# A fused recurrence and expert layer: three more down projections in rounded passes, and the casts of w1 later in the head

## The chip, the cores and the metric

The kernel runs on one core of one Trainium2 chip. A core has TensorE (PE, matrix multiplication, writes PSUM banks), VectorE (DVE), ScalarE (ACT), GpSimd (POOL) and SyncE (SP, here only DMA issue). Each engine works through its own list of instructions in order, and they meet at semaphores alone. The metric is the device time of one execution in microseconds (us).

## The reference

A small recurrence makes 32 steps over 32 sequences of width 128; its 1024 states (8 token tiles of 128) go through RMS normalisation and a mixture of 16 experts, of which each token uses its top 4. Cut to what matters here:

```python
h = tanh(x_t @ Wx + b + h @ Wh)                    # 32 steps, one after the other
xn = h * rsqrt(mean(h*h) + EPS) * norm_scale
vals, idx = top_k(xn @ wg + bg, 4); gates = softmax(vals)
a = minimum(up_a(xn), 7); b = clip(up_b(xn), -7, 7)          # xn @ w1 + b1, for every expert
s = a * sigmoid(1.702 * a) * (b + 1)
y = s @ w2 + b2                                             # the down projection
out = x + h + sum over experts of gate * y
```

All of it is in float32. A float32 product can be made in two ways on PE: directly, on float32 operands (slow passes), or as three passes on rounded operands, high x high, low x high and high x low, where an operand is split into its rounded half (`_hi`) and what is left over (`_lo`). The up projections all run as three passes, the down projections in part.

## The kernel before, in words

**Chunks and units.** The 8 token tiles form three chunks of 2, 2 and 4 tiles. The expert work is cut into 32 units of 512 columns: units 0 to 7 (chunk 0) and 8 to 15 (chunk 1) hold two experts on 256 tokens each, units 16 to 31 (chunk 2) one expert on 512 tokens. Unit 12 holds experts 8 and 9, unit 13 experts 10 and 11, unit 15 experts 14 and 15, unit 18 expert 2.

**Slots.** PE runs one slot per unit v: the up projection of v into `psA` (half a) and `psB` (half b), steps of the recurrence while there are any, and then the down projection of unit v - 6 (LAG). Before the up of v it waits until the DVE has finished `act` of unit v - 2. So the up of unit 18 and the down of unit 12 share slot 18, and the down of unit 13 stands in slot 19.

**From up to down.** ACT turns `psA` into a relu and a swish, DVE makes `lin` from `psB` and then `act` from both; the gate product `actg` = `act` x `gate_cols` is made on POOL for most units and on DVE for those in DVE_PRODUCT. A unit in SPLIT goes two steps further: ACT copies `actg` into `act_hi` (act_high), and POOL subtracts to make `act_lo` (act_low); both have their place five slots after the unit's up, by `split_slot`. PE's down of such a unit has three passes, and only the third needs `act_lo`. All other downs take `actg` and `w2_sb` as float32.

**The weights of the split downs.** `w2_high` (ACT) and `w2_low` (POOL) round w2 and subtract; the tables W2_HIGH and W2_LOW name the slot of each piece. Before, 8 experts in pieces of 2, 3 and 3 (128x256 and 128x384).

**POOL's list.** POOL does in slot v: `xn_low` (the low half of the normalised states), `power_rstd`, `power_expo` and `place_expo` of the routing, `w2_low`, the product of unit v - 3, `act_low`, and `add_residuals`. The routing of the last token pair (q = 3) has its rstd in slot 12, its expo in slot 13, its `xn_low` in slot 14 and its residual in slot 15. Up 16, the first of chunk 2, needs that `xn_low` for the third pass of its half a.

**The head.** The first eight steps of the recurrence run before any expert work: PE makes a step, ACT its tanh, and the next step needs that tanh. ACT also rounds w1 (`w1_high`, 16 casts, L526 in the profile), and the constant W1_AT says from which step on a cast stands behind the tanh.

Line numbers of the profile: up L913, direct down L957, split down L948, act_high L554, w2_high L562, w1_high L526, tanh L518, POOL product L461, act_low L470, w2_low L477, expo L422, xn_low L437, DVE product L818.

## Time and profile before

| | us |
|---|---|
| median of 3 runs | 106.09 |
| the three runs | 107.77, 105.43, 106.09 |
| the profiled execution, whole | 105.31 |
| its span in the profile | 103.2 |
| PE busy | 97.3 (94%) |
| DVE, ACT, POOL busy | 70.3, 69.2, 69.5 |

The profile shows one execution; 2.1 us of its time lie outside the span. Busy shares are averages over stages with different limits, so the stage around the change is read from the timeline, where each row has its start and its duration in us. A matmul's duration there includes the drain of the array; what it costs is the distance from its start to that of the next one.

### The profile page before, as it was taken

How to read it: one execution, taken by the hardware profiler on the slowest of the kernel's cores; microseconds unless marked ns; L12 is line 12 of the kernel's file. 1: busy time of each engine (PE TensorE's matmuls, PEld its weight loads, DVE VectorE, ACT ScalarE, POOL GpSimd, SP SyncE). 2: the span in 40 equal slices, each digit the busy share in tenths (PEclk: the TensorE clock that was granted, in tenths of full speed). 3: DMA queues.
4: the chain of work that ended last, by engine and by line, in shares of the span. 5: the costliest groups of instructions: out<-in, count | busy, mean ns of one | idle time of the engine just before them, and what ended most of it. 6: DMA issues, size and time to landing. Idle time of an engine off the chain costs nothing.

```text
span 103.2 us, 1795 instructions
## 1 busy us (share of the span) xinstructions
PE 97.3 (94%) x569; PEld 85.8 (83%) x569; DVE 70.3 (68%) x181; ACT 69.2 (67%) x162; POOL 69.5 (67%) x82
## 2 busy tenths in 40 slices
PE   6798999999999999999999899999999999999970
PEld 2487889998999799998999788888888888889950
DVE  0300458978859974897669987857886978878530
ACT  3336697999786894669767777556678679697000
POOL 6002546999485998099673999999659359859300
PEclk9999999999999999999999999999999999999999
DMA  2898950007970008940099300994010000000012
GB/s 51 204 380 268 404 202 1 0 10 162 341 308 11 0 6 214 403 202 3 16 264 392 154 0 22 314 357 176 0 51 3 6 0 0 0 0 0 0 51 51
DMA packets 5000, 12.97 MB, mean 126 GB/s; under 512 B 752, under 2 KB 1792, under 8 KB 4992
## 3 DMA queue, kind: packets, MB, share of 16 engines
q1 hardware_dynamic: 4672, 12.66, 36.2%
q10 hardware_dynamic: 320, 0.21, 0.7%
q8 instruction: 4, 0.07, 0.2%
q14 instruction: 4, 0.03, 0.1%
HBM read 12.28 MB, written 0.59 MB: 125 GB/s over the span
## 4 chain that ended last, share of the span: by engine, by line
PE 77%; DVE 10%; DMA 6%; ACT 3%; issue 1%; SPq 1%; DVEq 0%
PE psA L913 21%; PE psB L913 19%; PE psY L957 6%; DMA w_sb<-in_w 6%; PE psR L957 5%; PE psM L948 3%; PE psY L948 3%; DVE lin L789 2%; PE psX L858 2%; DVE act L812 2%; PE psR L858 2%; PE psY L858 2%; PE psM L969 2%; PE psY L969 2%; PE psM L957 2%; PE psM L867 1%
## 5 line engine op out<-in xcount | busy, mean ns | idle before, releaser
L789 DVE TENSOR_SCALAR lin<-psB,one_b1b 128x256 f32<-128x256 f32 (+1 forms) x48 | 25.9, 568 | 12.0 <-PE psB L913 11.9
L590 ACT ACTIVATE psA<-psA,lim_b1a 128x256 f32<-128x256 f32 (+1 forms) x48 | 23.9, 513 | 14.7 <-PE psA L913 14.5
L461 POOL TENSOR_TENSOR actg<-act,gate_cols 128x512 f32<-128x512 f32 x25 | 31.9, 1287 | 1.6 <-DMA gate_cols<-gate_rows 1.6
L602 ACT ACTIVATE psA<-psA,limit_col 128x512 f32<-128x512 f32 x32 | 21.1, 658 | 0.8
L913 PE MATMUL psA<-xn_hi,w_hi 128*128 128x256 f32 (+1 forms) x48 | 19.1, 399 | 0.4 <-DVE act L812 0.3
L812 DVE SCALAR_TENSOR_TENSOR act<-lin,psA 128x512 f32<-128x512 f32 x26 | 17.9, 687 | 1.8 <-DVE lin L789 1.1
L913 PE MATMUL psB<-xn_hi,w_hi 128*128 128x256 f32 (+1 forms) x48 | 16.1, 336 | 0.0
L913 PE MATMUL psB<-xn_lo,w_hi 128*128 128x256 f32 (+1 forms) x48 | 15.6, 324 | 0.0
L913 PE MATMUL psA<-xn_hi,w_lo 128*128 128x256 f32 (+1 forms) x48 | 15.6, 324 | 0.0
L913 PE MATMUL psB<-xn_hi,w_lo 128*128 128x256 f32 (+1 forms) x48 | 15.5, 324 | 0.0
L913 PE MATMUL psA<-xn_lo,w_hi 128*128 128x256 f32 (+1 forms) x48 | 15.3, 323 | 0.0
L470 POOL TENSOR_TENSOR act_lo<-actg,act_hi 128x512 fp32r<-128x512 f32 x8 | 10.2, 1292 | 6.1 <-ACT act_hi L554 6.1
L444 POOL TENSOR_TENSOR w_lo<-w_sb,w_hi 128x256 fp32r<-128x256 f32 x13 | 9.1, 744 | 6.4 <-ACT w_hi L526 6.4
L957 PE MATMUL psY<-actg,w_sb 128*128 128x256 f32 x40 | 11.1, 391 | 0.0
L422 POOL TENSOR_TENSOR expo<-euler,diff 128x6 f32<-128x6 f32 x4 | 5.3, 1326 | 7.8 <-DVE diff L691 7.8
L913 PEld LDWEIGHTS psA<-xn_hi,w_hi 128*128 128x128 f32 x48 | 9.4, 195 | 1.3 <-issue 1.0
L913 PEld LDWEIGHTS psB<-xn_hi,w_hi 128*128 128x128 f32 x48 | 9.4, 195 | 0.7
L913 PEld LDWEIGHTS psB<-xn_hi,w_lo 128*128 128x128 f32 x48 | 9.4, 195 | 0.7
L913 PEld LDWEIGHTS psB<-xn_lo,w_hi 128*128 128x128 f32 x48 | 9.4, 195 | 0.7
L913 PEld LDWEIGHTS psA<-xn_lo,w_hi 128*128 128x128 f32 x48 | 9.2, 194 | 0.7
L913 PEld LDWEIGHTS psA<-xn_hi,w_lo 128*128 128x128 f32 x48 | 9.4, 196 | 0.3
L957 PE MATMUL psR<-actg,w_sb 128*128 128x256 f32 x32 | 8.2, 379 | 0.0
(113 smaller groups left out, 177.0 us busy)
## 6 DMA issues: line engine op xcount, KB each, us to landing
gate_cols<-gate_rows SPq DMA_DIRECT2D x16, 512.0 KB, 5.7
w_sb<-in_w SPq DMA_DIRECT2D x4, 512.0 KB, 7.8
w_sb<-in_w SPq DMA_DIRECT2D x4, 256.0 KB, 9.1
out<-yT SPq DMA_DIRECT2D x3, 128.0 KB, 1.7
wx_x_sb<-in_wx_x SPq DMA_DIRECT2D x1, 320.0 KB, 6.2
wx_x_sb<-in_wx_x SPq DMA_DIRECT2D x2, 128.0 KB, 2.7
small_h<-in_small ACTq DMA_DIRECT2D x1, 105.0 KB, 2.8
gate_rows<-gT SPq DMA_DIRECT2D x4, 16.0 KB, 1.4
```

The source lines that it names most:

```text
L422: nc.gpsimd.tensor_tensor(expo[:, tq, 1:K], euler[:, :, :], diff[:, tq, 1:K], ALU.pow).then_inc(pool_chain, 1)
L444: nc.gpsimd.tensor_tensor(w1_lo[:, pe_, a, :], w1_sb[:, pe_, a, :], w1_hi[:, pe_, a, :].bitcast(F32), ALU.subtract).then_inc(w1_half_ready, 1)
L461: nc.gpsimd.tensor_tensor(by_pair(actg[:, u % SUM_DEPTH, w]), by_pair(act[:, u % ACT_DEPTH, w]), gate_block(u, w), ALU.mult).then_inc(actg ...
L470: nc.gpsimd.tensor_tensor(act_lo[:, i % SPLIT_DEPTH, :], actg[:, u % SUM_DEPTH, :], act_hi[:, i % SPLIT_DEPTH, :].bitcast(F32), ALU.subtra ...
L590: last = nc.scalar.activation(psA[u % 2][:, o], psA[u % 2][:, o], ACT.Relu, scale=-1.0, bias=lim_b1a[:, e0 + k:e0 + k + 1])
L602: nc.scalar.activation(psA[u % 2][:, 0:w], psA[u % 2][:, 0:w], ACT.Gelu_apprx_sigmoid, scale=-1.0, bias=limit_col[:, :]).then_inc(swish_do ...
L789: last = nc.vector.tensor_scalar(lin[:, v % 2, o], psB[v % 2][:, o], one_b1b[:, e0 + k:e0 + k + 1], LIMIT + 1.0, ALU.add, ALU.min)
L812: nc.vector.scalar_tensor_tensor(to, lin[:, v % 2, 0:w], 1.0 - LIMIT, psA[v % 2][:, 0:w], ALU.max, ALU.mult).then_inc(act_done, 1)
L858: nc.tensor.matmul(step_psum(t), wh_sb, hT[:, t * N:(t + 1) * N], start=False, stop=True, skip_group_check=True).then_inc(step_mm, 1)
L913: last = nc.tensor.matmul(bank[:, part(c, k)], w[:, e0 + k, a, :], x_part[:, cols(c)], start=((k, m) in first), stop=((k, m) in end))
L948: last = nc.tensor.matmul(y, w[:, i, :], x_part[:, i % SPLIT_DEPTH, o], start=False, stop=False)
L957: last = nc.tensor.matmul(y, w2_sb[:, e0 + k, :], actg[:, u % SUM_DEPTH, a], start=False, stop=(e0 + k == E - 1))
```

## The change

Units 12, 13 and 15 join SPLIT, so their downs run as three passes on `act_hi`, `act_lo`, `w2_hi` and `w2_lo`. All 16 experts' w2 are split, in four pieces of four experts (128x512); the order is experts 8 to 11, 12 to 15, 0 to 3, 4 to 7, on ACT in slots 8, 12, 13 and 14, on POOL in slots 13, 13, 15 and 16, and on POOL they now stand ahead of the expo of their slot. The product of unit 12 moves from POOL to DVE, by way of the bank `psX`, and the last transposes of the gates into `psX` wait for it. In the head the casts of w1 begin three steps later on ACT, the subtractions on POOL stand behind the two rstd, and the rest of x is loaded ahead of w1. The output tile shares the memory of `xn`.

```diff
--- before.py
+++ after.py
@@ -58,14 +58,15 @@
 
 
     FIRST = UNIT0[NC - 1]
-    SPLIT = [u for u in range(FIRST + 2, NU - 4) if u % 4]
-    SPLIT_RUNS = [[u for u in SPLIT if u // 4 == k] for k in sorted({u // 4 for u in SPLIT})]
-    W2_HIGH, W2_LOW = [13, 14, 17], [16, 17, 18]
+    SPLIT = [FIRST - 4, FIRST - 3, FIRST - 1] + [u for u in range(FIRST + 2, NU - 4) if u % 4]
+    W2_ORDER = [2, 3, 0, 1]
+    W2_HIGH, W2_LOW = [8, 12, 13, 14], [13, 13, 15, 16]
+    EW = E // len(W2_ORDER)
     SPLIT_DEPTH = 3
-    DVE_PRODUCT = list(range(FIRST + 4, NU, 2))
+    DVE_PRODUCT = [FIRST - 4] + list(range(FIRST + 4, NU, 2))
 
     STEP_SLOTS = 2
-    W1_AT = 2
+    W1_AT = TL + 1
     HEAD = TL * CHUNKS[0]
     STATS = [None] + [(TL * 2 * (q + 1) - 1 - HEAD) // STEP_SLOTS + 1 for q in range(1, NQ)]
     RSTD = [None] + [v + 1 for v in STATS[1:]]
@@ -150,9 +151,9 @@
         actg = sb("actg", [P, SUM_DEPTH, W])
         act_hi = sb("act_hi", [P, SPLIT_DEPTH, W], F32R)
         act_lo = sb("act_lo", [P, SPLIT_DEPTH, W], F32R)
-        w2_hi = sb("w2_hi", [P, len(SPLIT), H], F32R)
-        w2_lo = sb("w2_lo", [P, len(SPLIT), H], F32R)
-        yT = sb("yT", [P, NT * P])
+        w2_hi = sb("w2_hi", [P, E, H], F32R)
+        w2_lo = sb("w2_lo", [P, E, H], F32R)
+        yT = xn
 
         psA = [pb("psA0"), pb("psA1")]
         psB = [pb("psB0"), pb("psB1")]
@@ -263,11 +264,9 @@
             h = W // 2
             return [slice(0, h), slice(h, W)] if u == NU - 1 else [slice(0, width(u))]
 
-        def w2_run(i):
-
-            run = SPLIT_RUNS[i]
-            k = SPLIT.index(run[0])
-            return slice(k, k + len(run)), slice(run[0] - FIRST, run[-1] + 1 - FIRST)
+        def w2_part(i):
+
+            return slice(W2_ORDER[i] * EW, (W2_ORDER[i] + 1) * EW)
 
         def split_slot(u):
 
@@ -346,11 +345,10 @@
         def _(sp):
             sp.dma_start(wx_x_sb[:, 0:H + P], wx_x[:, 0:H + P]).then_inc(wx_x0_loaded, 16)
             sp.dma_start(wx_x_sb[:, H + P:H + 3 * P], wx_x[:, H + P:H + 3 * P]).then_inc(x1_loaded, 16)
+            sp.dma_start(wx_x_sb[:, H + 3 * P:], wx_x[:, H + 3 * P:]).then_inc(x_loaded, 16)
             for g in range(NG):
                 ge = slice(g * EG, (g + 1) * EG)
                 sp.dma_start(w1_sb[:, ge, :, :], w1[:, ge, :, :]).then_inc(w1_loaded[g], 16)
-                if g == 0:
-                    sp.dma_start(wx_x_sb[:, H + 3 * P:], wx_x[:, H + 3 * P:]).then_inc(x_loaded, 16)
                 if g == 1:
                     sp.dma_start(bg_sb[:, :], bg.partition_broadcast(P)).then_inc(bg_loaded, 16)
             for g in range(NG):
@@ -472,16 +470,15 @@
 
             def w2_low(i):
 
-                to, es = w2_run(i)
+                es = w2_part(i)
                 pool.wait_ge(w2_hi_ready, i + 1)
-                nc.gpsimd.tensor_tensor(w2_lo[:, to, :], w2_sb[:, es, :], w2_hi[:, to, :].bitcast(F32),
+                nc.gpsimd.tensor_tensor(w2_lo[:, es, :], w2_sb[:, es, :], w2_hi[:, es, :].bitcast(F32),
                                         ALU.subtract).then_inc(w2_lo_ready, 1)
 
-            w1_low(0, 1)
             power_rstd(0)
-            w1_low(1, 1)
             power_rstd(1)
-            w1_low(2, 1)
+            for p in range(W1_SHARED):
+                w1_low(p, 1)
             power_expo(0)
             place_expo(0)
             for p in range(W1_SHARED, NP):
@@ -492,11 +489,11 @@
                     xn_low(pair_group(q))
                 for q in at(STATS, v):
                     power_rstd(pair_group(q))
+                for i in at(W2_LOW, v):
+                    w2_low(i)
                 for q in at(RSTD, v):
                     power_expo(q)
                     place_expo(q)
-                for i in at(W2_LOW, v):
-                    w2_low(i)
                 if v >= POOL_LAG and v - POOL_LAG not in DVE_PRODUCT:
                     gate_product(v - POOL_LAG)
                 for u in SPLIT:
@@ -556,10 +553,10 @@
 
             def w2_high(i):
 
-                to, es = w2_run(i)
+                es = w2_part(i)
                 for g in range(NG):
                     acte.wait_ge(w2_loaded[g], 16)
-                nc.scalar.activation(w2_hi[:, to, :], w2_sb[:, es, :], ACT.Copy).then_inc(w2_hi_ready, 1)
+                nc.scalar.activation(w2_hi[:, es, :], w2_sb[:, es, :], ACT.Copy).then_inc(w2_hi_ready, 1)
 
             acte.wait_ge(small_loaded, 16)
             for t in range(HEAD):
@@ -568,10 +565,10 @@
                     square(0)
                 elif t == HEAD - 1:
                     square(1)
-                elif W1_AT <= t:
-                    w1_high(t - W1_AT - (t > TL))
+                elif t >= W1_AT:
+                    w1_high(t - W1_AT)
             acte.wait_ge(consts_ready, 1)
-            for k in range(HEAD - W1_AT - 2, 2 * NP):
+            for k in range(HEAD - 1 - W1_AT, 2 * NP):
                 w1_high(k)
             for u in range(NU):
                 c, e0, r = unit(u)
@@ -805,6 +802,7 @@
                     w = width(v)
                     if v in DVE_PRODUCT:
                         to = psX[:, 0:w]
+                        dve.wait_ge(gS_ready, NQ if v > LAST_T else NQ - 1)
                     else:
                         to = act[:, v % ACT_DEPTH, 0:w]
                         if v >= ACT_DEPTH and v - ACT_DEPTH not in DVE_PRODUCT:
@@ -893,6 +891,8 @@
                 pe.wait_ge(scale_done, q + 1)
                 if q:
                     pe.wait_ge(gS_ready, q)
+                if q == NQ - 1:
+                    pe.wait_ge(actg_dve, 1)
                 for k, j in enumerate(pair_tiles(q)):
                     last = nc.tensor.transpose(psX[0:GR, k * P:(k + 1) * P], gates_w[:, j, 0:GR], ident[:, :])
                 last.then_inc(gates_mm, 1)
@@ -937,15 +937,18 @@
 
                 if u in SPLIT:
                     i = SPLIT.index(u)
-                    pe.wait_ge(w2_lo_ready, [u in run for run in SPLIT_RUNS].index(True) + 1)
+                    pe.wait_ge(w2_lo_ready, W2_ORDER.index(e0 // EW) + 1)
                     passes = ((w2_hi, act_hi), (w2_lo, act_hi), (w2_hi, act_lo))
                     for m, (w, x_part) in enumerate(passes):
                         if m == 2:
                             pe.wait_ge(act_lo_ready, i + 1)
                         else:
                             pe.wait_ge(act_hi_ready, i + 1)
-                        for o, y in y_parts(c):
-                            last = nc.tensor.matmul(y, w[:, i, :], x_part[:, i % SPLIT_DEPTH, o], start=False, stop=False)
+                        for k in range(r):
+                            for o, y in y_parts(c):
+                                a = part(c, k) if r > 1 else o
+                                last = nc.tensor.matmul(y, w[:, e0 + k, :], x_part[:, i % SPLIT_DEPTH, a], start=False,
+                                                        stop=(m == 2 and e0 + k == E - 1))
                     last.then_inc(y_mm, 1)
                     return
                 wait_product(pe, u)
```

**Order on POOL, slots 12 to 17.** POOL from the product of unit 9 on (`actg` are products, `w2_lo` the pieces of w2, `expo` and `hot` the routing of the last pair, `wx_x_sb` its residual). Before:

```order
43 L461 TENSOR_TENSOR actg<-act,gate_cols 128x512
44 L422 TENSOR_TENSOR expo<-euler,diff 128x2x3
45 L430 TENSOR_TENSOR hot<-hot,expo 128x128
46 L461 TENSOR_TENSOR actg<-act,gate_cols 128x512
47 L437 TENSOR_TENSOR xn_lo<-xn,xn_hi 128x256
48 L461 TENSOR_TENSOR actg<-act,gate_cols 128x512 x2
49 L451 TENSOR_TENSOR wx_x_sb<-wx_x_sb,small_h 128x256
50 L477 TENSOR_TENSOR w2_lo<-w2_sb,w2_hi 128x256
51 L461 TENSOR_TENSOR actg<-act,gate_cols 128x512
52 L477 TENSOR_TENSOR w2_lo<-w2_sb,w2_hi 128x384
53 L461 TENSOR_TENSOR actg<-act,gate_cols 128x512
```

The same stretch in the changed kernel, from the product of unit 9 to the low half of unit 12:

```order
40 L459 TENSOR_TENSOR actg<-act,gate_cols 128x512
41 L475 TENSOR_TENSOR w2_lo<-w2_sb,w2_hi 128x512 x2
42 L420 TENSOR_TENSOR expo<-euler,diff 128x2x3
43 L428 TENSOR_TENSOR hot<-hot,expo 128x128
44 L459 TENSOR_TENSOR actg<-act,gate_cols 128x512
45 L435 TENSOR_TENSOR xn_lo<-xn,xn_hi 128x256
46 L459 TENSOR_TENSOR actg<-act,gate_cols 128x512
47 L475 TENSOR_TENSOR w2_lo<-w2_sb,w2_hi 128x512
48 L449 TENSOR_TENSOR wx_x_sb<-wx_x_sb,small_h 128x256
49 L475 TENSOR_TENSOR w2_lo<-w2_sb,w2_hi 128x512
50 L459 TENSOR_TENSOR actg<-act,gate_cols 128x512 x2
51 L468 TENSOR_TENSOR act_lo<-actg,act_hi 128x512
```

Two pieces of w2 moved ahead of the expo, two more stand behind the product of unit 11, the product of unit 12 is gone, and a new `act_lo` follows the products of units 13 and 14.

**Order on PE, end of slot 18.** The half b of up 18, the down of unit 12 and the first pass of up 19, with the semaphores that each waits for. Before:

```order
304 L913 MATMUL psB0<-xn_hi,w1_hi 128x512 [waits lin_done]
305 L913 MATMUL psB0<-xn_hi,w1_lo 128x512
306 L913 MATMUL psB0<-xn_lo,w1_hi 128x512
307 L957 MATMUL psR<-actg,w2_sb 128x256 [waits actg_done]
308 L957 MATMUL psR<-actg,w2_sb 128x256
309 L913 MATMUL psA1<-xn_hi,w1_hi 128x512 [waits act_done]
```

The same place in the changed kernel:

```order
306 L913 MATMUL psB0<-xn_lo,w1_hi 128x512
307 L950 MATMUL psR<-act_hi,w2_hi 128x256 [waits act_hi_ready,w2_lo_ready]
308 L950 MATMUL psR<-act_hi,w2_hi 128x256
309 L950 MATMUL psR<-act_hi,w2_lo 128x256 [waits act_hi_ready]
310 L950 MATMUL psR<-act_hi,w2_lo 128x256
311 L950 MATMUL psR<-act_lo,w2_hi 128x256 [waits act_lo_ready]
312 L950 MATMUL psR<-act_lo,w2_hi 128x256
313 L913 MATMUL psA1<-xn_hi,w1_hi 128x512 [waits act_done]
```

Two direct matmuls became six rounded ones, and the fifth waits for POOL's `act_lo`, with up 19 behind it.

## Rows read from the trace of the kernel before

**Rows 1.** The page's first part: busy us, share of the span, instructions.
```profile
PE 97.3 (94%) x569; PEld 85.8 (83%) x569; DVE 70.3 (68%) x181; ACT 69.2 (67%) x162; POOL 69.5 (67%) x82
```
**Rows 2.** Busy time by engine, 59 to 74 us: stretch, length, busy (instructions), clock, DMA.
```profile
59.00:74.00 15.00, 14.72 (x68) 12.34 (x68) 11.81 (x20) 9.61 (x18) 14.85 (x14) 1.00 0.42 150
```
**Rows 3.** Timeline, PE: start, us, engine, line, output<-inputs, count; direct and split downs.
```profile
65.48 1.03 PE L957 MATMUL psR<-actg,w_sb 128*128 128x256 f32 x4
66.16 0.58 PE L913 MATMUL psA<-xn_hi,w_hi 128*128 128x512 f32 x1
...
67.72 1.03 PE L957 MATMUL psR<-actg,w_sb 128*128 128x256 f32 x4
68.40 0.58 PE L913 MATMUL psA<-xn_hi,w_hi 128*128 128x512 f32 x1
...
79.19 0.28 PE L948 MATMUL psY<-act_hi,w_hi 128*128 128x256 f32 x1
...
79.66 0.28 PE L948 MATMUL psY<-act_lo,w_hi 128*128 128x256 f32 x1
...
79.90 0.40 PE L913 MATMUL psA<-xn_hi,w_hi 128*128 128x512 f32 x1
...
81.99 0.40 PE L913 MATMUL psA<-xn_hi,w_hi 128*128 128x512 f32 x1
```
**Rows 4.** Timeline, the head, PE and ACT; in brackets the idle time before.
```profile
6.92 0.63 PE L858 MATMUL psY<-small_h 128*128 128x32 f32 x2
7.50 0.42 ACT L526 ACTIVATE w_hi<-w_sb 128x256 fp32r<-128x256 f32 x1 [0.63 <-DMA w_sb<-in_w]
7.82 0.27 ACT L518 ACTIVATE small_h<-psY,small_h 128x32 f32<-128x32 f32 x1
...
8.15 0.64 PE L858 MATMUL psX<-small_h 128*128 128x32 f32 x2 [0.59 <-ACT small_h L518]
...
8.82 0.29 ACT L518 ACTIVATE small_h<-psX,small_h 128x32 f32<-128x32 f32 x1 [0.43 <-PE psX L858]
```
**Rows 5.** Timeline, POOL.
```profile
52.44 1.29 POOL L461 TENSOR_TENSOR actg<-act,gate_cols 128x512 f32<-128x512 f32 x1
55.72 1.32 POOL L422 TENSOR_TENSOR expo<-euler,diff 128x6 f32<-128x6 f32 x1 [1.99 <-DVE diff L691]
...
57.48 1.28 POOL L461 TENSOR_TENSOR actg<-act,gate_cols 128x512 f32<-128x512 f32 x1
...
59.40 2.53 POOL L461 TENSOR_TENSOR actg<-act,gate_cols 128x512 f32<-128x512 f32 x2
...
62.48 0.74 POOL L477 TENSOR_TENSOR w_lo<-w_sb,w_hi 128x256 fp32r<-128x256 f32 x1
...
64.42 1.01 POOL L477 TENSOR_TENSOR w_lo<-w_sb,w_hi 128x384 fp32r<-128x384 f32 x1
...
67.59 6.25 POOL L461 TENSOR_TENSOR actg<-act,gate_cols 128x512 f32<-128x512 f32 x5
...
78.43 1.30 POOL L470 TENSOR_TENSOR act_lo<-actg,act_hi 128x512 fp32r<-128x512 f32 x1
```
**Rows 6.** Timeline, PE, the first up of chunk 2.
```profile
59.28 0.47 PE L913 MATMUL psA<-xn_hi,w_hi 128*128 128x512 f32 x1 [0.28 <-DVE act L812]
...
59.83 0.40 PE L913 MATMUL psA<-xn_lo,w_hi 128*128 128x512 f32 x1
```
**Rows 7.** Timeline, DVE: the half b of unit 13, and a product on DVE.
```profile
53.27 0.87 DVE L789 TENSOR_SCALAR lin<-psB,one_b1b 128x256 f32<-128x256 f32 x2 [0.86 <-PE psB L913]
...
71.68 0.69 DVE L818 TENSOR_TENSOR actg<-psX,gate_cols 128x512 f32<-128x512 f32 x1
```
**Rows 8.** The chain that ended last: start, us, work; ups of units 0 and 1.
```profile
15.04 1.62 PE psA L913 x6
...
16.93 1.44 PE psB L913 x6
...
19.44 0.79 PE psB L913 x6
```

## The prediction

> **What bounds the kernel now.** I read the page's busy times first: PE is busy for 94% of the span, the other engines for about two thirds [rows 1]. That makes PE the bound on average and says nothing yet of the stage that the change touches. So I took the busy times of that stage next: from 59 to 74 us PE works for 14.72 of 15.00 us and POOL for 14.85, while ACT works for 9.61 [rows 2]. The reader should see two full engines there. PE is full because it is the bound. POOL is full because it is behind: its list was held up earlier, when it stood idle for 1.99 us ahead of the expo at 55.72 [rows 5], and it then works without a gap. Its delay costs nothing before, since a direct down in slot 18 needs a product that POOL made in slot 16. Then I read the timelines: what a down costs PE [rows 3], the spacing of POOL's instructions [rows 5], the entry into chunk 2 [rows 6], the head [rows 4].
>
> **Gain: three downs.** A slot of chunk 2 with a direct down lasts from up to up 68.40 - 66.16 = 2.24 us, one with a split down 81.99 - 79.90 = 2.09 [rows 3]. So a down that is split saves 0.15, and three save 0.45, if nothing waits. The six new matmuls have the 256 columns of the old split ones, so I take the same spacing. If they cost as much as direct ones, the 0.45 is zero.
>
> **Gain: the head.** ACT waited 0.63 for w1, cast until 7.92, and the tanh of the fourth step stood behind that: it began at 7.82, 0.90 after its step on PE at 6.92. The undisturbed one began 8.82 - 8.15 = 0.67 after its step [rows 4]. So 0.23 goes. The ends are 0.1 and 0.23: the work that then starts earlier runs at first at a low speed [rows 8], where time gained is worth half. I take 0.15. The casts now run after the head, but half a of unit 0 needs only the first; the last of x is loaded earlier, so that its use, which comes earlier too, finds it.
>
> **Costs that I set to nothing.** The product of unit 12 takes 0.69 on DVE and falls into the 0.86 for which DVE waits for PE ahead of the `lin` of unit 13 [rows 7]; without that gap it would delay `act` of unit 13 by 0.7. ACT gets three copies `act_hi`, at most 0.84 each (twice the 128x256 cast's 0.42 [rows 4]), in a stage where it idles for 5.39 of 15 us [rows 2]; of these the copy of unit 13 waits for POOL's product of unit 13, and the relu and swish of unit 18 queue behind it, but PE wants their result for up 20 only, after the waits told below. The last transposes of the gates wait for a product done some seven us before.
>
> **Cost: POOL's list.** This is the term that decides. A 128x512 instruction of POOL costs 6.25 / 5 = 1.25 in a row of its kind, and an `act_lo` ends 1.30 after its start [rows 5]. The new pieces of w2 are 128x512 subtractions of the same types as `act_lo`, so I take 1.25 for them. They cost at least 1.01, what the 128x384 piece took, and at most 1.30 [rows 5]. Replayed from the product of unit 9, which is held by the routing and not by POOL (all times in those of the trace before):
> - product 9 from 52.44, so POOL is free at 53.69. Two pieces of w2: 56.19. The expo begins there and not at 55.72.
> - expo and hot take 57.48 - 55.72 = 1.76: 57.95. Product 10 and `xn_low` take 59.40 - 57.48 = 1.92: 59.87 [rows 5].
> - product 11: 61.12. Third piece of w2: 62.37. The residual, 62.48 - 59.40 - 2.50 = 0.58: 62.95. Fourth piece: 64.20. Products 13 and 14: 66.70.
> - `act_lo` of unit 12 then ends at 68.00; product 15 begins at 67.95, and `act_lo` of unit 13 ends at 70.50.
>
> Now PE. `xn_low` ends at about 59.9 and its pass of up 16 began at 59.83 [rows 6]; with the hand-over I set PE 0.12 late from there. The third pass stands 79.66 - 79.19 = 0.47 after the start of a split down [rows 3]. The down of unit 12 began at 65.48, so its third pass would run at 65.48 + 0.47 + 0.12 = 66.07, and its `act_lo` comes at 68.00: **PE stands for 1.93 us**. Nothing can pass it: up 19 is behind. With the 0.24 of the last pass (79.90 - 79.66) up 19 starts at 68.24 and not at 66.16, 2.08 late. The third pass of unit 13's down is then due at 67.72 + 2.08 + 0.47 = 70.27, and waits 0.23 for 70.50. Up 20 starts at 70.74 and not at 68.40, 2.34 late; in this the gains of units 12 and 13 are contained. For unit 15 POOL is in time: products 16 and 17 and its `act_lo` end at 70.45 + 2.50 + 1.30 = 74.25, while PE wants it at 67.72 + 2 x 2.24 + 2.34 + 0.47 = 75.01. That down gives its 0.15. Two hand-overs from POOL to PE add some 0.06 each (from the end of the tanh at 8.09 to the step at 8.15 [rows 4]). From slot 22 on all is as before, and PE, the bound, gets nothing back.
>
> **The clock.** Six matmuls of an up take 1.62 and 1.44 at first and 0.79 later [rows 8]: 0.24 to 0.27 and 0.13 for 256 columns, about what 1.2 and 2.4 GHz make of them. PE had worked in short pieces with gaps before the slow ones, and without gaps before the fast ones. The granted clock reads 1.00 in the stage of the change [rows 2], and PE has no stop of two microseconds after its speed rose. So the rows can't exclude that a stop of 1.93 brings the low level back; I take none, since PE has worked without a gap for long before it. The Trainium skill (TensorE: Matmul & The Clock Gate, Part 1) has it that the array's clock is at the low level by default, that work releases it, and that idleness brings it back. By that rule taken strictly the sum would be the rival with the clock below; no run here shows it.
>
> **The sum.** 2.34 - 0.15 - 0.15 + 0.12 = 2.16, on the profiled execution's 105.31: 107.47. That execution is 0.12 under the lowest of the three runs and 0.78 under their median; I add the 0.12 and **predict 107.6 us**. With the pieces of w2 at 1.01 all of POOL's times come 0.96 earlier: 106.5. With every one of POOL's 128x512 instructions 0.05 dearer (1.30), eleven up to the second `act_lo`: 108.1; a median drawn up like that of the runs before reaches 108.3.
>
> **Rivals.**
> - *POOL is in time* (the other side: a little faster). The place is the third pass of unit 12's down, and the point is `act_lo` done by 66.07. That asks POOL for 14.31 us of work in 12.38: its nine 128x512 instructions would have to cost 1.04 each. For it: the four pieces of w2 have no row of their own size, the product of unit 12 has left the list, and two pieces use POOL's idle 1.99. Against it: the pieces at 1.01 alone recover half, and the products and `act_lo` have rows. It gives 105.31 - 0.45 - 0.15 = 104.7.
> - *The clock falls in the stop.* Then ups after it run as the first two half ups did [rows 8]; as long a slow stretch costs (1.62 - 0.79) + (1.44 - 0.79) = 1.5: 109.1. For it: the stop is longer than any gap of PE after its speed rose. Against it: it is short beside the work around it, and PE runs four of the six matmuls ahead of it.
> - *The three passes are no cheaper.* Beside the waits the splits of units 12 and 13 don't matter, since POOL sets when they end; only unit 15's 0.15 is lost: 107.8, in the range of the likeliest.
> - *Half a wait*: what POOL does is as in the sum, but something holds PE as well (the expo, `act` of unit 14), or lets POOL begin earlier; about 106.
>
> **How the numbers follow.** Forecast with the third rival 0.70 (106.5 to 108.3), POOL in time 0.08, clock 0.14, half a wait 0.08. The range leaves out the first rival and the edges: 105.6 to 109.2. A measurement of this kernel can tell about 2% from no change, that is 2.1 us, and the sum of 2.16 lies on that line. Of the 0.70 I give 0.37 to slower and 0.33 to the same; the clock is slower; POOL in time is the same, but for 0.02 faster; half a wait the same. Faster 0.02, same 0.47, slower 0.51.
>
> **What the profile after would show.** Right, if PE waits for `act_lo` once for about 1.9 us and once for about 0.2, in the downs of units 12 and 13 and not of 15; if POOL has no gap from the rstd of the last pair to the `act_lo` of unit 15, and its expo begins about 0.5 later against PE; if slots from 22 on last as before; if the tanh of the fourth step begins about 0.67 after its step. Wrong, if pieces of w2 take much under 1.2 on POOL, if PE reaches slot 18 late for another reason, or if ups after the stop take 1.4 for six matmuls.

## The result, and the profile after

The changed kernel takes **108.4 us** (median of ten executions, 107.94 to 109.22), the kernel before 106.53 in the same measurement: a ratio of 1.0225, 95% interval 1.017 to 1.0279. So the change costs time, but whether 2% of it, the line between "slower" and "the same" in the prediction, the interval leaves open. Some executions are slower as a whole; ratios and their intervals leave them out, medians do not. The forecast was 107.6 in 105.6 to 109.2. The profiled execution took 107.9 with a span of 106.1, where that of before took 105.31 with 103.2.

In the kernel after, L950 is a split down, L960 a direct one, L913 an up; on POOL L475 is a piece of w2's low half, L468 `act_low`, L459 a gate product, L442 a low half of w1, L420 the expo; on DVE L674 is `logits`, L810 `act`. First the page's busy times, as in [rows 1], and what PE waited for (total us, times, longest):

```profile
PE 97.7 (92%) x575; PEld 85.8 (81%) x575; DVE 72.5 (68%) x182; ACT 71.6 (67%) x166; POOL 74.3 (70%) x85
```
```profile
PE psR L950 <- POOL act_lo L468: 1.4, 1, 1.4
PE psA L913 <- DVE act L810: 1.4, 1, 1.4
```

PE is still the bound on average, and 2 points less busy. Two waits of 1.4 us are new. I had forecast the first alone; the second was 0.28 before [rows 6]. The stretch of [rows 2] says the same, by engine (busy us of PE, PEld, DVE, ACT, POOL, granted clock, DMA share, GB/s):

```profile
59.00:74.00 15.00, 12.05 (x59) 9.77 (x58) 10.12 (x19) 9.86 (x18) 15.00 (x14) 1.00 0.42 150
```

PE works for 12.05 of 15 us where it had worked for 14.72. The timeline of PE after shows where it stands: start, us, line, and in brackets the idle time before.

```profile
60.61 0.47 PE L913 MATMUL psA<-xn_hi,w_hi 128*128 128x512 f32 x1 [1.36 <-DVE act L810]
...
65.20 0.58 PE L913 MATMUL psA<-xn_hi,w_hi 128*128 128x512 f32 x1
...
67.02 0.40 PE L950 MATMUL psR<-act_hi,w_lo 128*128 128x256 f32 x2
68.86 0.50 PE L950 MATMUL psR<-act_lo,w_hi 128*128 128x256 f32 x2 [1.44 <-POOL act_lo L468]
69.20 0.40 PE L913 MATMUL psA<-xn_hi,w_hi 128*128 128x512 f32 x1
69.43 0.39 PE L913 MATMUL psA<-xn_hi,w_lo 128*128 128x512 f32 x1
...
70.80 0.40 PE L950 MATMUL psR<-act_hi,w_lo 128*128 128x256 f32 x2
71.35 0.50 PE L950 MATMUL psR<-act_lo,w_hi 128*128 128x256 f32 x2
```

Up 16 starts at 60.61, 1.33 after its place in [rows 6]. The third pass of unit 12's down would have come one pass (0.23) after the second, at 67.25, and starts at 68.86: PE stands (does nothing) for 1.61. That of unit 13 is due at 71.03 and starts at 71.35: 0.32. Why POOL is late, and why DVE is, stand in their timelines. POOL first:

```profile
53.92 2.52 POOL L475 TENSOR_TENSOR w_lo<-w_sb,w_hi 128x512 fp32r<-128x512 f32 x2
57.05 1.33 POOL L420 TENSOR_TENSOR expo<-euler,diff 128x6 f32<-128x6 f32 x1 [0.60 <-DVE diff L688]
...
61.97 1.27 POOL L475 TENSOR_TENSOR w_lo<-w_sb,w_hi 128x512 fp32r<-128x512 f32 x1
...
63.81 1.28 POOL L475 TENSOR_TENSOR w_lo<-w_sb,w_hi 128x512 fp32r<-128x512 f32 x1
65.04 2.54 POOL L459 TENSOR_TENSOR actg<-act,gate_cols 128x512 f32<-128x512 f32 x2
67.53 1.27 POOL L468 TENSOR_TENSOR act_lo<-actg,act_hi 128x512 fp32r<-128x512 f32 x1
```

The list is the one of the prediction, with pieces of 1.23 to 1.24 from start to start, but for one thing: the expo doesn't follow the two pieces. POOL is done at 56.44 and idles for 0.60, because DVE's `diff` is late. The DVE rows:

```profile
52.68 0.69 DVE L816 TENSOR_TENSOR actg<-psX,gate_cols 128x512 f32<-128x512 f32 x1
53.50 0.88 DVE L786 TENSOR_SCALAR lin<-psB,one_b1b 128x256 f32<-128x256 f32 x2
...
55.02 1.47 DVE L674 SCALAR_TENSOR_TENSOR logits<-raw,rstd,bg_sb 128x16 f32<-128x16 f32 x2
...
56.80 0.17 DVE L688 TENSOR_TENSOR diff<-top 128x8 f32<-128x8 f32 x1
...
59.78 0.69 DVE L810 SCALAR_TENSOR_TENSOR act<-lin,psA 128x512 f32<-128x512 f32 x1
```

The same two `logits` in the kernel before, where POOL idles beside them:

```profile
54.78 0.37 DVE L677 SCALAR_TENSOR_TENSOR logits<-raw,rstd,bg_sb 128x16 f32<-128x16 f32 x2
```

Two `logits` instructions of 16 columns take 1.47 us in the changed kernel, and 0.37 beside an idle POOL. Apart, the first, at the very end of POOL's first piece, takes 0.23 and the second 1.32: it starts at 55.16, when POOL's second piece starts, and ends at 56.48, when that has ended. Behind it in DVE's list are `diff`, the sum of the gates (which needs POOL's `hot`, and that the expo) and `act` of unit 14, on which up 16 waits. In the head the same happens in small, beside the three low halves of w1:

```profile
13.78 2.15 POOL L442 TENSOR_TENSOR w_lo<-w_sb,w_hi 128x256 fp32r<-128x256 f32 x3
...
15.26 0.84 DVE L674 SCALAR_TENSOR_TENSOR logits<-raw,rstd,bg_sb 128x16 f32<-128x16 f32 x2
```
```profile
14.87 0.55 PE L913 MATMUL psA<-xn_hi,w_hi 128*128 128x256 f32 x1
...
20.26 0.41 PE L856 MATMUL psR<-small_h 128*128 128x32 f32 x2
20.72 0.36 PE L913 MATMUL psA<-xn_hi,w_hi 128*128 128x256 f32 x1
```

Up 0 starts 0.17 earlier than in [rows 8], but up 2 at 20.72 where the trace of before has it at 20.43.

**The theory** that the experiments test: POOL's added subtractions read SBUF, and while one runs, an instruction of DVE that reads two operands from SBUF (`logits`: `raw` and `bg_sb`) stands still. So the changed kernel has three separate costs: POOL's list ahead of `act_lo`, as forecast; up 16; and the head. The rival: DVE's delay is only a matter of the order in POOL's queue, or a consequence of POOL's work being too much.

### The profile page after: what moved, and what is told of

The parts are those of the page before. It is cut to its first block, busy times and chain, and to the rows that moved or that the text cites. A ratio compares the mean times of both kernels' runs of the same rounds, so it can differ in the third digit from the quotient of the medians.

```text
span 106.1 us, 1826 instructions
## 1 busy us (share of the span) xinstructions
PE 97.7 (92%) x575; PEld 85.8 (81%) x575; DVE 72.5 (68%) x182; ACT 71.6 (67%) x166; POOL 74.3 (70%) x85
## 4 chain that ended last, share of the span: by engine, by line
PE 70%; POOL 10%; DVE 8%; issue 5%; DMA 3%; ACT 3%; POOLq 0%; DVEq 0%; ACTq 0%
PE psA L913 18%; PE psB L913 16%; PE psY L960 6%; POOL actg L459 4%; PE psY L856 3%; PE psM L950 3%; PE psY L950 3%; DMA wx_x_sb<-in_wx_x 3%; POOL act_lo L468 2%; PE psR L856 2%; PE psX L856 2%; PE psY L848 2%; PE psM L972 2%; DVE lin L786 2%; PE psY L972 2%
## 5 line engine op out<-in xcount | busy, mean ns | idle before, releaser
L459 POOL TENSOR_TENSOR actg<-act,gate_cols 128x512 f32<-128x512 f32 x24 | 30.7, 1290 | 1.5 <-DMA gate_cols<-gate_rows 1.5
L913 PE MATMUL psA<-xn_hi,w_hi 128*128 128x256 f32 (+1 forms) x48 | 18.6, 387 | 1.5 <-DVE act L810 1.4
L810 DVE SCALAR_TENSOR_TENSOR act<-lin,psA 128x512 f32<-128x512 f32 x25 | 17.2, 686 | 1.9 <-DVE lin L786 0.7
L468 POOL TENSOR_TENSOR act_lo<-actg,act_hi 128x512 fp32r<-128x512 f32 x11 | 14.1, 1290 | 5.4 <-ACT act_hi L551 5.4
L913 PE MATMUL psB<-xn_hi,w_hi 128*128 128x256 f32 (+1 forms) x48 | 16.1, 336 | 0.0
L913 PE MATMUL psA<-xn_hi,w_lo 128*128 128x256 f32 (+1 forms) x48 | 15.6, 325 | 0.0
L913 PE MATMUL psB<-xn_lo,w_hi 128*128 128x256 f32 (+1 forms) x48 | 15.5, 324 | 0.0
L913 PE MATMUL psB<-xn_hi,w_lo 128*128 128x256 f32 (+1 forms) x48 | 15.5, 324 | 0.0
L913 PE MATMUL psA<-xn_lo,w_hi 128*128 128x256 f32 (+1 forms) x48 | 15.3, 323 | 0.0
L412 POOL TENSOR_TENSOR rstd<-meansq,neg_half 128x2 f32<-128x2 f32 (+1 forms) x5 | 3.5, 695 | 11.6 <-DVE meansq L634 10.0
L913 PEld LDWEIGHTS psA<-xn_hi,w_hi 128*128 128x128 f32 x48 | 9.4, 195 | 2.5 <-issue 2.1
L960 PE MATMUL psY<-actg,w_sb 128*128 128x256 f32 x40 | 11.1, 391 | 0.0
L913 PEld LDWEIGHTS psB<-xn_hi,w_hi 128*128 128x128 f32 x48 | 9.4, 195 | 0.7
L913 PEld LDWEIGHTS psB<-xn_hi,w_lo 128*128 128x128 f32 x48 | 9.4, 196 | 0.7
L913 PEld LDWEIGHTS psB<-xn_lo,w_hi 128*128 128x128 f32 x48 | 9.4, 195 | 0.7
L913 PEld LDWEIGHTS psA<-xn_lo,w_hi 128*128 128x128 f32 x48 | 9.2, 194 | 0.7
L913 PEld LDWEIGHTS psA<-xn_hi,w_lo 128*128 128x128 f32 x48 | 9.4, 196 | 0.2
L442 POOL TENSOR_TENSOR w_lo<-w_sb,w_hi 128x256 fp32r<-128x256 f32 x13 | 9.1, 742 | 0.0
L420 POOL TENSOR_TENSOR expo<-euler,diff 128x6 f32<-128x6 f32 x4 | 5.3, 1327 | 5.4 <-DVE diff L688 5.4
## 6 DMA issues: line engine op xcount, KB each, us to landing
small_h<-in_small ACTq DMA_DIRECT2D x1, 105.0 KB, 2.8
```

The source lines that it names most:

```text
L420: nc.gpsimd.tensor_tensor(expo[:, tq, 1:K], euler[:, :, :], diff[:, tq, 1:K], ALU.pow).then_inc(pool_chain, 1)
L442: nc.gpsimd.tensor_tensor(w1_lo[:, pe_, a, :], w1_sb[:, pe_, a, :], w1_hi[:, pe_, a, :].bitcast(F32), ALU.subtract).then_inc(w1_half_ready, 1)
L459: nc.gpsimd.tensor_tensor(by_pair(actg[:, u % SUM_DEPTH, w]), by_pair(act[:, u % ACT_DEPTH, w]), gate_block(u, w), ALU.mult).then_inc(actg ...
L468: nc.gpsimd.tensor_tensor(act_lo[:, i % SPLIT_DEPTH, :], actg[:, u % SUM_DEPTH, :], act_hi[:, i % SPLIT_DEPTH, :].bitcast(F32), ALU.subtra ...
L810: nc.vector.scalar_tensor_tensor(to, lin[:, v % 2, 0:w], 1.0 - LIMIT, psA[v % 2][:, 0:w], ALU.max, ALU.mult).then_inc(act_done, 1)
L913: last = nc.tensor.matmul(bank[:, part(c, k)], w[:, e0 + k, a, :], x_part[:, cols(c)], start=((k, m) in first), stop=((k, m) in end))
```

## The experiments

**1 and 2. The two waits apart.** Each kernel moves two of the four pieces of w2. The first takes the late two out of POOL's list before `act_lo`; the second takes the two from ahead of the third expo (and ScalarE's cast of one of them to an earlier slot).

```diff
-    W2_HIGH, W2_LOW = [8, 12, 13, 14], [13, 13, 15, 16]
+    W2_HIGH, W2_LOW = [8, 12, 13, 14], [13, 13, 21, 22]     # late
+    W2_HIGH, W2_LOW = [8, 9, 13, 14], [9, 11, 15, 16]       # early
```

> The changed kernel with only the third and fourth piece of w2 moved on GpSimd, from slots 15 and 16 to 21 and 22, behind the low halves of units 12, 13 and 15. Theory A (two causes: GpSimd's list is late for the third passes, and VectorE's logits of the last pair stand still while GpSimd works on the second piece of w2): PE's waits for act_lo (1.44 and about 0.3) go, the two logits keep their 1.47 and PE's wait of 1.36 ahead of up 16 stays; about 106.1 us profiled against 107.9. Theory B (GpSimd's list alone: everything comes from the 5 us of w2 on it): with half of that work moved, the wait ahead of up 16 shrinks too; about 105.4.

> The changed kernel with only the first two pieces of w2 moved, on ScalarE to slots 8 and 9 and on GpSimd to slots 9 and 11, away from the expo of the last pair. Theory A: the two logits take 0.37 again and the wait ahead of up 16 falls from 1.36 to about 0.3, but GpSimd then idles ahead of the expo as it did before, its act_lo of unit 12 comes no earlier than 67.7 in the times of the kernel before, and PE waits about 1.5 for it and 0.2 for unit 13; about 107.2. Theory B: GpSimd's list is shorter by two pieces in the stage, so the wait for act_lo goes; about 105.3.

Measured: 106.28 (ratio to the kernel before 1.0011, 0.9954 to 1.0067) and 106.97 (1.016, 1.0114 to 1.0205). In the first PE waits 1.4 us on DVE's `act`, as in the row shown above, and no longer on `act_lo`. What PE waits for in the second:

```profile
PE psR L950 <- POOL act_lo L468: 1.5, 1, 1.5
PE psA L913 <- DVE act L810: 0.3, 1, 0.3
```

Each edit takes away one wait and leaves the other: there are two causes. What each is worth is best read in the traces from up 2 to up 23, which leaves the head out: 57.62 us in the changed kernel (20.72 to 78.34), 55.49 in the first (21.35 to 76.84), 56.56 in the second (20.70 to 77.26). That is 2.13 and 1.06; with all four pieces moved (run 12 below) it is 54.49 (20.72 to 75.21), 3.13 less, so the two add up. In the whole time only the first gain is clear: the second's interval overlaps that of the changed kernel (1.017 to 1.0279), which was timed in another round.

**3 and 4. POOL's work alone, reading or only writing.** The kernel before, with work of POOL that nobody needs ahead of the third expo: a subtraction that reads w2, or two memsets. The edits, shortened:

```diff
                 for q in at(RSTD, v):
+                    # in slot 13, first kernel:
+                    nc.gpsimd.tensor_tensor(scratch, w2_sb[0:8], w2_sb[0:8], ALU.subtract)      # 128x1024
+                    # in slot 13, second kernel:
+                    nc.gpsimd.memset(scratch, 0.0); nc.gpsimd.memset(yT, 0.0)                   # 128x1100, 128x1024
                     power_expo(q)
```

> The kernel before, with one operation more: a tensor_tensor of 128x1024 on POOL (1.25 us per 512 columns in the traces so far, so some 2.5 us), that reads w2 and writes a buffer that nobody reads, issued in slot 13 ahead of the third expo, where the changed kernel has its two pieces of w2's low half. Nothing else of the change. Theory A (an operation of DVE with two inputs in SBUF is held until POOL's running tensor_tensor ends): the two logits near 53 to 55 us take over 1 us together where they took 0.37, the matmul of up 16 waits 1 to 1.5 us on DVE's act, and the time is 106.1 to 106.8 against some 105.4 of a run like the profiled one of before. Rival B (only POOL's own queue: expo issued behind the extra work): the logits keep 0.37, expo starts later by what the extra work sticks out past its input, and POOL has no idle time ahead of expo.

> The kernel before, with two memsets on POOL in the same place (slot 13, ahead of the third expo), 128x1100 and 128x1024, into buffers that nobody needs then: POOL is streaming but reads nothing. If what holds DVE's logits is POOL's reading of SBUF, the logits keep 0.37 us for two and the time is that of before, some 105.4. If any streaming on POOL holds them, the logits take over 1 us where a memset runs beside them and up 16 waits as in the changed kernel, some 106.3.

One execution each: 105.57 and 106.12. These two times tell nothing, as the head differs between executions by more (below); the traces decide. The subtraction, on POOL, DVE and PE:

```profile
53.37 1.90 POOL L499 TENSOR_TENSOR scratch<-w_sb 128x1024 f32<-128x1024 f32 x1
...
54.46 0.98 DVE L683 SCALAR_TENSOR_TENSOR logits<-raw,rstd,bg_sb 128x16 f32<-128x16 f32 x2
...
59.57 0.47 PE L919 MATMUL psA<-xn_hi,w_hi 128*128 128x512 f32 x1 [0.89 <-DVE act L818]
```

The memsets:

```profile
54.48 1.02 POOL L497 MEMSET scratch<- 128x1100 f32 x1
55.43 0.96 POOL L498 MEMSET yT<- 128x1024 f32 x1
...
55.59 0.37 DVE L681 SCALAR_TENSOR_TENSOR logits<-raw,rstd,bg_sb 128x16 f32<-128x16 f32 x2
...
60.10 0.47 PE L917 MATMUL psA<-xn_hi,w_hi 128*128 128x512 f32 x1 [0.28 <-DVE act L816]
```

The subtraction ends at 55.27, and `logits`, issued at 54.46, is held until then: 0.61 more than 0.37, and up 16 waits 0.89, 0.61 more than 0.28. (I had said over 1 us: the subtraction took 1.90, not the 2.5 of two products.) Beside a memset `logits` keeps 0.37 and up 16 its 0.28. So it is POOL's reading that holds DVE here, until the end of the instruction that runs, and PE pays all of it.

The Trainium skill (SBUF — State Buffer, section Who interferes with whom) states this rule: a DVE instruction with two SBUF inputs contends with a GpSimd instruction that reads SBUF and not with one that only writes it; it calls the ports that the two share an exclusive lock, and lets the order of issue decide who is blocked. The traces agree for these instructions, with 1.32 and 0.98 against 0.37. They do not for every POOL instruction that reads SBUF: in the changed kernel DVE's `hot`, also with two operands in SBUF, runs inside POOL's expo (57.05 to 58.38) and is not held until its end:

```profile
57.51 0.29 DVE L701 TENSOR_TENSOR hot<-iota_e,top_f 128x128 f32<-128x128 f32 x1
```

It takes 0.29, as `xn_lo` of the same 128x128 on DVE does beside an idle POOL (at 12.61). The expo reads 6 columns, the pieces 512; which property decides was not tested.

**5. The order of slot 13 as it was.** The changed kernel with expo and hot ahead of the two pieces.

```diff
-                for i in at(W2_LOW, v):
-                    w2_low(i)
                 for q in at(RSTD, v):
                     power_expo(q)
                     place_expo(q)
+                for i in at(W2_LOW, v):
+                    w2_low(i)
```

> The changed kernel with the two lines of slot 13 in the order that they had before: expo and hot first, the two pieces of w2 behind them. Theory A, by the replay with the traced durations: the logits take 0.37 again and expo begins near 55.9, but the 1.2 us that POOL then idles ahead of it are lost for the pieces; xn_low ends near 62.1 and up 16's pass that reads it stands about 2 us, act_lo of unit 12 ends near 70.2 where it ended at 68.8: about 1.3 us slower than the changed kernel, 109.2 to 109.8. Rival (the pieces ahead of expo in POOL's queue were the whole loss at up 16): about 1.1 us faster than the changed kernel, 106.8 to 107.3.

Measured: 109.5 (ratio 1.0341, 1.0275 to 1.0407). From up 2 to up 23 its trace takes 58.87 (21.32 to 80.19), 1.25 more than the changed kernel, where the replay had 1.3. Its rows on POOL and PE:

```profile
56.43 1.32 POOL L420 TENSOR_TENSOR expo<-euler,diff 128x6 f32<-128x6 f32 x1 [2.00 <-DVE diff L688]
...
58.20 2.52 POOL L475 TENSOR_TENSOR w_lo<-w_sb,w_hi 128x512 fp32r<-128x512 f32 x2
...
60.00 0.47 PE L913 MATMUL psA<-xn_hi,w_hi 128*128 128x512 f32 x1 [0.28 <-DVE act L810]
...
62.68 0.50 PE L913 MATMUL psA<-xn_lo,w_hi 128*128 128x512 f32 x1 [1.98 <-POOL xn_lo L435]
```

Up 16 waits no more than before (0.28) at its start, and then 1.98 in its third matmul for `xn_lo`, which stands behind the pieces. The two idle microseconds of POOL ahead of the expo were worth using; what cost was that DVE has to read two operands in them.

**6 to 9. The head.** The head's part alone in the kernel before, once as in the change, once with one low half of w1 moved back between the two rstd; and this mended order in the changed kernel, twice.

```diff
             power_rstd(0)
+            w1_low(0, 1)                    # the mended order
             power_rstd(1)
-            for p in range(W1_SHARED):
+            for p in range(1, W1_SHARED):
                 w1_low(p, 1)
```

> The kernel before with the head's part of the change alone: the casts of w1 begin a step later, the last part of x is loaded ahead of w1, and POOL's three low halves of w1 are issued together behind both rstd. Theory A (the low halves hold the logits on DVE): the first logits take some 0.7 us as in the changed kernel, up 0 starts 0.15 to 0.2 earlier and up 2 some 0.25 later than in before where TensorE's clock doubles at the same place; time 105.6 to 106.1 for a median of before of 105.9, so no difference that can be told. Rival (the head gains as forecast, -0.15, and something else in the changed kernel made the 0.24): all ups 0.15 earlier.

> The same, with one of POOL's three low halves of w1 moved back between the two rstd, so that POOL is idle when the logits are made. Theory A with the reading that the run of the mended head lost its gain because TensorE's clock doubled some 1.8 us later in that execution (its 256-column matmuls stood 0.21 us apart until 19.9 us, those of the changed kernel until 18.0): in an execution where the clock doubles near 18.1 us, up 2 starts at 20.1 to 20.3 against 20.43 before, and the median is 0.1 to 0.3 below that of before. Rival (the mended order itself delays up 2): the clock doubles near 18.1 and up 2 still starts after 20.7.

> The changed kernel with only GpSimd's head mended: its first subtraction of w1 stands between the two rstd, so that three in a row no longer run beside VectorE's first logits. Theory A: those two logits take 0.37 and not 0.84, up 2 starts 0.3 to 0.4 earlier, and the kernel gains about 0.4: 107.5. Rival (up 2 is late because the casts of w1 on ScalarE end later): logits fall, but up 2 and the time don't move: 107.9.

> The changed kernel with one of POOL's low halves of w1 moved back between the two rstd, run a second time. Theory A (its first four runs of 108.2 to 109.5 all had TensorE's clock doubling late, as the profiled one, which costs 0.7): among more executions some lie at 107.2 to 107.6, and a trace in which the clock doubles near 18.1 us has up 2 at 20.1 to 20.4. Rival (the mended order gains nothing in the changed kernel): no execution under 107.7, whatever the clock.

Measured: the head's part alone 105.47 (ratio 1.0003, 0.9956 to 1.005). Its trace repeats the loss without the rest of the change: two `logits` take 0.85, and from up 0 to up 2 it takes 5.85 (14.69 to 20.54), as the changed kernel does (14.87 to 20.72), where the kernel before takes 5.39 (15.04 to 20.43). Mended, 105.84: the median is not under that of before (105.16), as was expected, a **miss**, and the ratio 0.9969 (0.9917 to 1.0022) holds the expected 0.1 to 0.3 and holds none. The mended order in the changed kernel: 108.3 (1.031, 1.0217 to 1.0403) the first time, where 107.5 was expected, a **miss**; 107.62 (1.0215, 1.0168 to 1.0262) the second time, five of six executions between 106.86 and 108.03. Beside the changed kernel's 1.0225 neither shows a gain in time. The trace of the mended head alone:

```profile
15.18 0.37 DVE L676 SCALAR_TENSOR_TENSOR logits<-raw,rstd,bg_sb 128x16 f32<-128x16 f32 x2
...
20.44 0.31 PE L857 MATMUL psR<-small_h 128*128 128x32 f32 x2
20.58 0.36 PE L912 MATMUL psA<-xn_hi,w_hi 128*128 128x256 f32 x1
```

`logits` is back at 0.37, and up 2 starts 0.14 after the step before it, where the changed kernel needs 0.46: that part of the theory holds. It starts at 20.58 and not at the expected 20.1 to 20.3, since TensorE's clock rose inside half a of up 1 here, which took 1.25 (18.18 to 19.43) where the changed kernel takes 0.93. The first run of the mended order in the changed kernel lost its gain elsewhere; its PE rows, with those of the changed kernel behind them:

```profile
18.29 0.56 PE L914 MATMUL psA<-xn_hi,w_hi 128*128 128x256 f32 x1
...
19.50 0.41 PE L914 MATMUL psA<-xn_lo,w_hi 128*128 128x256 f32 x1
...
19.91 0.38 PE L914 MATMUL psB<-xn_hi,w_hi 128*128 128x256 f32 x1
```
```profile
18.17 0.37 PE L913 MATMUL psA<-xn_hi,w_hi 128*128 128x256 f32 x1
...
19.10 0.36 PE L913 MATMUL psB<-xn_hi,w_hi 128*128 128x256 f32 x1
```

Half a of up 1 took 1.62 (18.29 to 19.91) and not 0.93 (18.17 to 19.10): its matmuls of 256 columns stand 0.21 us apart, the level of 1.2 GHz, and the step to 0.12, the level of 2.4 GHz, came only behind it. That is 0.69 lost, after PE work that is the same to 0.02 us up to 18.0. Which level a spacing is, the second run's trace shows: its granted clock is 0.50 from 14 to 16 us, where such matmuls stand 0.21 apart (14.39, 14.60), and 1.00 from 18 to 20, where they stand 0.12 apart (18.64, 18.76). In the changed kernel's trace and in the first run's the granted clock reads 1.00 in the head at either spacing, so there the spacing alone tells the level. In the second run's trace the step came inside half a of up 1. So the miss of the first profiled execution is this; that its three other executions (108.22 to 109.47) had it too was not traced. The mended order is not needed for a late step: run 5, with the changed kernel's own head and PE work that is the same to 0.01 us up to 18.0, has half a of up 1 in 1.71 (18.27 to 19.98), and the memset kernel, with the head of before, in 1.71 too (18.34 to 20.05). Whether the mended order makes it likelier stays open.

**10 to 12. A version without the waits.** All four pieces in slots where nobody waits for them, with the mended head (run twice) and with the head of before.

```diff
-    W2_HIGH, W2_LOW = [8, 12, 13, 14], [13, 13, 15, 16]
+    W2_HIGH, W2_LOW = [8, 9, 13, 14], [9, 11, 21, 22]
```

> The changed kernel with all three: the first two pieces of w2 on GpSimd in slots 9 and 11, the other two in slots 21 and 22, and the head as in the run before. Theory A: no long logits, no wait for act_lo, a wait of about 0.3 ahead of up 16; the head's 0.17 and three times 0.15 remain as a gain: 104.7, a ratio of 0.994 to the kernel before. Theory B or another cause (the split downs themselves cost PE time): no faster than before, 105.3 or more.

> The version of the third run again (all four pieces of w2's low half in slots 9, 11, 21 and 22, one of w1's low halves moved back between the two rstd), for a sharper interval and a second trace. Theory A: no wait on act_lo, up 16 waits 0.3 as in before, the three split downs give about 0.17 each and the head about 0.1 to 0.3: 0.6 to 0.8 us under before, ratio 0.992 to 0.995. Rival (the 0.9923 of the first time was the spread of the runs): 0.998 to 1.003.

> The same places for the pieces of w2, with the head as in the kernel before (casts from the third step, the last of x behind the first w1, POOL's three low halves spread between the rstd). Theory A: the three split downs give 0.5 us, nothing else differs from before: ratio about 0.995, and the difference to the version with the mended head, 0.1 to 0.3, is what the head's part is worth once it doesn't hold the logits. Rival (all of the gain of that version is in its head): no faster than before.

Measured: 105.26 and 105.16 with the mended head (ratios 0.9923, 0.987 to 0.9976, and 0.9857, 0.9785 to 0.9928), 105.0 with the old head (0.9931, 0.9886 to 0.9975). All three intervals lie below 1, so all are faster than the kernel before (by about 1%) and than the changed one, and no interval parts the two heads. In the trace of the one with the old head PE neither waits for `act_lo` nor more than 0.3 for `act`, and the third pass follows the second:

```profile
64.17 0.58 PE L915 MATMUL psA<-xn_hi,w_hi 128*128 128x512 f32 x1
...
65.98 0.40 PE L952 MATMUL psR<-act_hi,w_lo 128*128 128x256 f32 x2
66.22 0.40 PE L952 MATMUL psR<-act_lo,w_hi 128*128 128x256 f32 x2
...
75.21 0.58 PE L915 MATMUL psA<-xn_hi,w_hi 128*128 128x512 f32 x1
```

From up 18 to up 23 it takes 75.21 - 64.17 = 11.04; the trace of before takes 75.36 - 63.90 = 11.46. Three split downs are thus worth 0.42. The first matmul of an up behind a split down lasts until the next starts 0.23 later, behind a direct one 0.42 (65.20 to 65.62 in the changed kernel): most of the gain lies in the slot after the split.

## Why the prediction came out as it did, step by step

The time lies in the range, 0.8 above the forecast, and the largest forecast term is there. But two steps missed, by 1.36 us together (up 16 by 0.97, the head by 0.39), and that the sum is only 0.82 off is luck: other terms came 0.54 smaller together. The base moved as well: the prediction counted from 105.43, and the kernel before has its median at 106.53 in the same measurement, so from median to median the change costs 1.87, from profiled execution to profiled execution 2.59. Lateness against the trace of before, at up 23, where the two kernels part no further (the row of before, then that of the changed kernel):

```profile
75.36 0.58 PE L913 MATMUL psA<-xn_hi,w_hi 128*128 128x512 f32 x1
```
```profile
78.34 0.58 PE L913 MATMUL psA<-xn_hi,w_hi 128*128 128x512 f32 x1
```

| term | forecast | measured |
|---|---|---|
| head (up 2) | -0.15 | +0.29 (+0.24 from up 15 on) |
| up 16 | +0.12 | 1.33 - 0.24 = +1.09 |
| third pass of unit 12 stands | 1.93 | 1.61 |
| third pass of unit 13 stands | 0.23 | 0.32 |
| split downs, hand-overs, restarts | +0.03 | -0.28 (the rest) |
| sum | 2.16 | 78.34 - 75.36 = 2.98 |

- **POOL's list: right.** Pieces of 1.24 where 1.25 was taken, and from the start of the expo to the end of unit 12's `act_lo` 68.80 - 57.05 = 11.75 where the replay had 68.00 - 56.19 = 11.81. Unit 15 was in time, as said. PE stands 0.32 less than forecast since PE came 1.18 later (67.25, not 66.07) and POOL 0.80; the hand-over from POOL to PE, 0.06 (68.80 to 68.86), is in the 1.61 and was another term of the forecast.
- **"The expo begins there": wrong.** The replay let the expo follow the pieces at 56.19, taking its input for ready as in [rows 5]. The input itself was late, by POOL's pieces. This is the step that failed, and with it the 0.12 at up 16, which measured 1.09. The costs set to nothing looked at what DVE gained as work, not at what of DVE's work runs beside POOL's new work. The trace of before has such a case near its end: of two DVE products `actg` of 128x256, `act` by `gate_cols`, both in SBUF, the first runs beside a POOL product that ends at 96.35 and takes 0.70 (from 95.93), the second, alone, 0.41.
- **The head: wrong in sign.** The mechanism that I named is there: the tanh of the fourth step begins 0.68 after its step (7.65 - 6.97, forecast 0.67), up 0 0.17 earlier (forecast 0.15). The loss behind it, 0.46 at up 2, has the same cause as at up 16, and the forecast had no term for it: the low halves of w1 moved to where `logits` runs.
- **Product of unit 12 on DVE: right.** It took 0.69 from 52.68, and `lin` followed at 53.50, 0.23 after its place in [rows 7], which is the head's delay.
- **Split downs: right in size, put in the wrong place.** 0.42 for three (forecast 0.45). I had let those of units 12 and 13 vanish in the waits; as the gain lies in the up after the down, most of it remained, less some 0.10 for each third pass that starts after a stop (0.34 from 68.86 to 69.20, not 0.24).
- **The clock in the stop: didn't fall.** Behind the stop of 1.61 us the matmuls of 512 columns stand 0.23 apart (69.20, 69.43), as before it, at a granted clock of 1.00. Behind the stop of 1.98 in run 5, longer than the 1.93 of the forecast, they stand 0.23 apart too (63.01, 63.24). The Trainium skill (TensorE: Matmul & The Clock Gate, Part 1) has it that idleness brings the low level back. That stops of these lengths are enough for it, the strict reading on which the prediction's rival stood, the traces do not bear out.
- **The other rivals.** POOL in time is refuted by the wait for `act_lo`. Half a wait named `act` of unit 14 as something that could hold PE, and that is what held it; but it cost 1.09, and all that PE came later hid only 0.38 of the wait (1.18 - 0.80), so the 106 is refuted. That the three passes are no cheaper is refuted by the 0.42.

The profiled execution stands at 107.9 and not at 105.31 + 2.98 = 108.3, as the last ups and what lies around its span gave back 0.1 and 0.3.

## What to carry to other kernels

When work is put on GpSimd, list what VectorE runs in that stretch, and look for instructions with two operands in SBUF: even one of 0.2 us was held to the end of a GpSimd subtraction that reads 256 to 1024 columns, and all behind it in VectorE's list with it; beside a memset, or the expo of 6 columns, none was. Idle time of an engine ahead of an instruction that waits for another engine is free only if the work put there doesn't delay that other engine. And price waits from what arrives last when both sides move: here PE came later too, which hid 0.38 us of the wait.

## What the runs showed of the hardware that was not expected

- A `scalar_tensor_tensor` of 128x16 with two SBUF operands takes 0.23 us alone, and 1.32 beside a reading `tensor_tensor` of POOL of 1.28; two of them take 0.37 beside a memset.
- A `tensor_tensor` of DVE of 128x128 with two SBUF operands is not held by POOL's expo of 128x6 (1.33 us): it takes 0.29.
- The step of PE's clock from 1.2 to 2.4 GHz in the head falls at different places in executions whose PE work before it is the same to 0.02 us: at 18.0 us in the changed kernel's trace, behind 19.5 in the first trace of the mended order in it. The later step cost 0.69.
- A subtraction on POOL that reads the same 128x1024 operand twice took 1.90 us; two 128x512 ones with different operands took 2.52.
